# First cross attention: the fetches of the heads' sums spread over the last three rounds

## The diff under test

In round 14 (`h == XH - 2`) the sums of heads 8, 9 and 10 are fetched, behind that round's first row of maxima and the second half of the last keys. In round 15 those of heads 11, 12 and 13 are fetched, now ahead of the weights of head 14 (before, the six fetches of heads 8 to 13 stood behind the weights). Heads 0 to 3 stay where they were, behind the first row of round 15. Heads 4 to 7 are fetched right behind the last row of maxima, ahead of the store and the spreading of the last weights, where they stood behind both. The waits on the stores of sums are split in the same way. Work, sizes and the other engines' programs are the same.

```diff
                 if h < XH - 1:
                     load_stack(h + 1, 0)
                     load_q(h + 1)
+                if h == XH - 1:
+                    sp.wait_ge(o_stored[1], 16 * (XH // 2 - 1))
+                    for n in range(XHA + 3, XH - 2):
+                        load_nd(n)
                 if h > 0:
                     spread_weight(h - 1)
-                if h == XH - 1:
-                    sp.wait_ge(o_stored[0], 16 * (XH // 2 - 1))
-                    sp.wait_ge(o_stored[1], 16 * (XH // 2 - 1))
-                    for n in range(XHA, XH - 2):
-                        load_nd(n)
                 stack_negmax(NS * h)
...
                 else:
                     sp.wait_ge(scores, XST * (XN - 2))
                     for n in range(XHA // 2):
                         load_nd(n)
+                if h == XH - 2:
+                    sp.wait_ge(o_stored[0], 16 * (XH // 2 - 1))
+                    sp.wait_ge(o_stored[1], 16 * (XH // 2 - 2))
+                    for n in range(XHA, XHA + 3):
+                        load_nd(n)
...
             load_nd(XH - 2)
             stack_negmax(XN - 1)
+            for h in range(XHA // 2, XHA):
+                load_nd(h)
             store_weight(XH - 1)
             spread_weight(XH - 1)
-            for h in range(XHA // 2, XHA):
-                load_nd(h)
```

## The computation

```python
def _L0_xattn_ref(qkv, y):
    N_HEADS = 16
    bs, width, length = qkv.shape          # 1, 256, 512
    ch = width // N_HEADS                  # 16
    q = qkv.reshape(bs * N_HEADS, ch, length)
    k = v = y.reshape(bs * N_HEADS, ch, -1)
    scale = 1.0 / math.sqrt(math.sqrt(ch))
    weight = jnp.einsum('bct,bcs->bts', q * scale, k * scale)
    weight = jax.nn.softmax(weight, axis=-1)
    a = jnp.einsum('bts,bcs->bct', weight, v)
    return a.reshape(bs, -1, length)
...
x = x + _L0_xattn_ref(_layernorm(x, axis=-1), ctx_2048)
```

## The kernel as it stood

| what | value |
|---|---|
| timed runs, median (lowest to highest) | 1447.28 us (1446.05 to 1448.35) |
| profiled execution, its own time | 1461.28 us |
| its span in the trace | 1459.5 us |
| busy: PE, DVE, ACT, POOL | 96%, 79%, 65%, 9% |
| PEclk in slices 17 and 18 of 40 (from 620 to 693 us) | 8 and 6 tenths |
| last matmul of the first cross attention | about 698 us |

### Profiler output for the unedited kernel

How to read it: one execution, slowest core, us unless ns; L and a number is a source line. 1 busy time by engine, 2 the same in 40 slices (tenths; PEclk the granted TensorE clock), 3 DMA queues, 4 the chain that set the end, 5 groups by cost and what they waited for, 6 DMA issues and landing times. The chain is left out here.

```text
span 1459.5 us, 27413 instructions
## 1 busy us (share of the span) xinstructions
PE 1398.2 (96%) x10740; PEld 847.7 (58%) x10740; DVE 1154.7 (79%) x1672; ACT 945.0 (65%) x1770; POOL 138.2 (9%) x171
## 2 busy tenths in 40 slices
PE   3999999999999999999899899999989889999998
PEld 2433333333333333333457899999978664568998
DVE  5999999999999999984587566666658447887665
ACT  1588888888888888876284455545533631785553
POOL 4122222212111222110000000000000000000000
PEclk9999999999999999986999999999999999999999
DMA  7644665554555444462204645554445523104540
GB/s 176 146 109 99 167 151 123 120 142 108 123 122 114 113 110 96 79 93 40 87 1 181 238 174 180 198 182 172 173 172 246 231 103 128 66 1 159 191 177 37
DMA packets 46338, 194.50 MB, mean 133 GB/s; under 512 B 16985, under 2 KB 17409, under 8 KB 34177
## 3 DMA queue, kind: packets, MB, share of 16 engines
q1 hardware_dynamic: 46032, 192.77, 44.9%
q10 hardware_dynamic: 192, 0.20, 0.1%
HBM read 167.69 MB, written 21.83 MB: 130 GB/s over the span
## 5 line engine op out<-in xcount | busy, mean ns | idle before, releaser
L526 DVE TENSOR_REDUCE pm<-bank 128x1 f32<-128x1024 f32 x512 | 621.2, 1221 | 24.6 <-PE bank L607 19.1
L585 ACT ACTIVATE probs<-bank 128x512 f32<-128x512 f32 x1024 | 554.6, 598 | 112.3 <-PE bank L626 105.1
L607 PE MATMUL bank<-kst,qst 48*128 48x512 f32 x1024 | 375.1, 457 | 22.1 <-DMA qst<-qsplit 20.4
L626 PE MATMUL bank<-qst,kst 52*128 52x512 f32 (+1 forms) x1024 | 378.6, 458 | 2.9 <-DMA qst<-nscratch 2.0
L643 PE MATMUL bank<-probs,vext 128*32 128x256 f32 x3968 | 324.8, 400 | 0.0
L626 PEld LDWEIGHTS bank<-qst,kst 52*128 52x128 f32 (+1 forms) x1024 | 155.0, 189 | 219.2 <-ACT probs L585 188.5
L1292 PE MATMUL bank<-e_xhi,e_hi 128*128 128x256 f32 (+1 forms) x784 | 223.5, 285 | 5.0 <-DVE e_lo L1227 4.5
L1292 PE MATMUL bank<-e_xhi,e_lo 128*128 128x256 f32 (+1 forms) x784 | 223.2, 285 | 0.0
L1292 PE MATMUL bank<-e_xlo,e_hi 128*128 128x256 f32 (+1 forms) x784 | 223.2, 285 | 0.0
L643 PEld LDWEIGHTS bank<-probs,vext 128*32 128x32 f32 x3968 | 79.0, 109 | 185.7 <-issue 96.3
L607 PEld LDWEIGHTS bank<-kst,qst 48*128 48x128 f32 x1024 | 151.5, 189 | 29.6 <-DMA qst<-qsplit 20.4
(11 more groups left out here) (220 smaller groups left out, 1521.0 us busy)
## 6 DMA issues: line engine op xcount, KB each, us to landing
raw<-wall SPq DMA_DIRECT2D x34, 1536.0 KB, 6.6
kst<-kscratch SPq DMA_DIRECT2D x192, 128.0 KB, 4.5
raw<-wall SPq DMA_DIRECT2D x10, 2304.0 KB, 8.5
kscratch<-ksplit SPq DMA_DIRECT2D x15, 1024.0 KB, 4.6
kraw<-ctx_rows SPq DMA_DIRECT2D x16, 512.0 KB, 6.3
vraw<-ctx_vt SPq DMA_DIRECT2D x16, 512.0 KB, 7.2
ctxT<-ctxT SPq DMA_DIRECT2D x8, 1024.0 KB, 11.6
nat<-ctx_chunks SPq DMA_DIRECT2D x6, 1024.0 KB, 21.6
```

Of the source, the lines that this page charges most:

```text
L526: nc.vector.tensor_reduce(pm[:, h % 2, r % 4, c:c + 1], bank[:, 2 * (r % 2):2 * (r % 2) + 2, :], AX.XY, ALU.max).then_inc(pre_reduced, 1)
L585: nc.scalar.activation(probs[:, (XST * k + n) % PR, :], bank[:, S_BANK[k][n], :], ACT.Exp, scale=XSCALE).then_inc(probs_ready, 1)
L607: ins = nc.tensor.matmul(bank[:, 2 * (r % 2) + j, :], qst[64 * j:64 * j + KR, h, tt * P:tt * P + P], kst[64 * j:64 * j + KR, h % 2, c * 51 ...
L626: nc.tensor.matmul(bank[:, S_BANK[k][n], :], kst[64 * j:64 * j + rows, h % 2, m * P:m * P + P], qst[64 * j:64 * j + rows, h, :], start=Tru ...
```

## Measured

The edit hardly moved the run time (-0.39%).

| what | before | after |
|---|---|---|
| timed, median (lowest to highest) of 18 | 1447.32 us (1444.6 up; one outlier of 4515.4) | 1442.28 us (1440.64 to 1445.1) |
| profiled execution, its own time | 1461.28 us | 1442.28 us |
| its span | 1459.5 us | 1440.5 us |

The ratio after to before is 0.9961, with a 95% interval of 0.9946 to 0.9976: faster by 0.4%, 5.0 us. (All ratios here leave out executions more than 1.5% above the fastest of their kernel.) A ratio is not the quotient of the two medians, so the two can differ: by 0.9961 it would be 5.6 us, by the medians it is 5.0. The profiled executions differ by 19 us, almost four times as much. That gap between 19 and 5 is what had to be explained.

What follows compares the result with a forecast made beforehand. TensorE was taken to set the pace, fed by the rows of maxima, VectorE and ScalarE. Removing 1.5, 8.5 and 5 us, together 15 us, from the timed 1447.28 us gave 1432 us, range 1428 to 1446.

Steps and rivals of the forecast that it cites:

- the price of the missed row: Last two rounds of the first cross attention: 1.5 us of TensorE waiting, 8.5 us and 5 us at lower clock; sum 15 us.
- the row was late, and why: Round 15: the store of maxima queues behind six 256 KB fetches, so its loads are issued 5.4 us later.
- the clock falls behind such a wait: After TensorE idles 1.51 us in round 15, its clock falls from 2.4 to 1.2 GHz until about 681 us.
- The tail term: Stage end: with TensorE earlier, VectorE's work on late heads 4 to 7 would end last by some 4 us; removed.
- its doubt: Timed runs may never miss the rows, so their clock does not fall; only the 4 us are left: 1443 us.
- the terms for the row: Round 15 and after: 1.5 us wait, 8.5 us from 664 us back to 644, 5 us to 683; 15 us.
- The rival on the slower side: Three fetches in round 14 delay its row beyond 2.4 us slack; 20 us longer at 1.2 GHz, 1456 us; slower: chance 0.06.

## Afterwards

### Why the prediction missed

**The main cause of the 5 us is the tail of the stage.** The 5 us are the difference of the medians, 1447.32 and 1442.28 us. In an ordinary execution of the kernel before, VectorE waited for the fetches of heads 4 to 7, which stood in SyncE's program behind the store and the spreading of the last weights. They landed at 676.65 us, and 8.6 us of additions, a reciprocal and an update ended at 685.2 us, 2.5 us behind TensorE's last sums (682.7 us). With these four fetches moved ahead of the weights, and nothing else, the kernel took 1443.22 us against 1446.9 (ratio 0.9964, 0.9944 to 0.9984), 3.7 us of the 5. With everything but that move it took 1445.73 us (0.9982, 0.9963 to 1.0001), 1.2 us.

**The step that failed: the price of the missed row.** In round 15 TensorE waits for a row of maxima that comes late. The forecast took 15 us off for that: 1.5 us of waiting, 8.5 us and 5 us for the half clock that followed, for 37 us. These numbers came from one profiled execution of 1461.28 us, and they were taken off the timed median of 1447.28 us, which hardly held them. Profiled again, the unchanged kernel had a span of 1444.5 us, not 1459.5: TensorE missed the row by 1.19 us, and the granted clock stayed at 2.4 GHz. So the term was mis-sized: not 15 us but about 1.2 us in the ordinary execution. For the profiled execution of 1461.28 us itself it was about right: there TensorE's last sums came 62.4 us after the row's store, in the kernel after 46.1 us. Of the 15 us between the two traces of the unchanged kernel, 12.3 lie between that store and the next stage's first fetch (65.8 against 53.5 us). Of 74 timed executions of the kernel before (one of 4515 us apart), 9 took 1454 us or more and one took 1460 or more; the execution that the forecast rested on, at 1461.28 us, is longer than all of them. The granted clock averaged over an execution goes with its time: 0.985 to 0.989 in the seven of the nine for which it is on record, 0.994 to 0.996 in those under 1447 us. Why one execution falls and another doesn't is not shown.

**That the row was late, and why, was right.** The row's store was queued behind six fetches of 256 KB and the weights, so that its loads followed it after 5.0 to 5.4 us, in the three traces with the six fetches together (two of the kernel before, one with only the tail changed), and after 6.9 us with two transfers more; with the fetches spread it was 1.43 us (1.44 in one trace). The Trainium skill says of this on the page "DMA: Bandwidth & Descriptors", under "Queues, rings and completion order", that on each DMA engine the descriptors of one issuing engine's queue are consumed in ring order; by that rule the small store comes up on a DMA engine only after what SyncE had issued to it before, and these times agree.

**That the clock falls behind such a wait was right as a mechanism, wrong as a certainty.** In the four traces in which TensorE waited for the row, for 1.19, 1.47, 1.51 and 3.31 us, the clock stayed, fell for about 10 us, fell for 37 us and fell for about 14 us. With the row made 2.1 us later the median rose by 13.5 us, to 1460.75 us, the executions scattering over 24 us. The Trainium skill calls the number of matmuls at the lower clock at a kernel's start "run-variable" for one and the same kernel ("TensorE: Matmul & The Clock Gate", Part 1, "What's actually happening"). Here the time at the lower clock in the middle of a stage varied in the same way: 0 and 37 us in two executions of the kernel before.

**The tail term was about right and was undervalued.** The forecast said that with TensorE earlier the old order would end last by some 4 us. With only the fetches of heads 8 to 13 spread, VectorE's chain ended 3.1 us behind TensorE's last sums (685.60 against 682.55 us), and moving heads 4 to 7 was worth 3.7 us by the medians. The forecast also named as its doubt a world in which only the tail is gained, 1443 us. The measured 1442.28 us is close to that number, but in part by luck: its condition was that timed runs never miss the row, and the ordinary execution did miss it, by 1.19 us. The gap of 14 us between the profiled and the timed runs of before, near the 15 us of the terms for the row, was the sign for it. The profiled execution of the kernel after took 1442.28 us, its median, so profiling as such did not cost 14 us.

**The rival on the slower side did not happen.** The forecast feared that the three fetches put into round 14 would make that round's row late enough for TensorE to wait, and gave 1456 us for it. They delayed the row by 1.0 us (2.45 against 1.44 us from store to loads), less than its slack, and TensorE did not wait.

**How the 5 us add up.** Between the traces of an ordinary execution of before and of after, the next stage's first fetch moves from 688.73 to 684.80 us, 3.9 us: 1.3 us is the missed row (VectorE's last row of maxima comes at 654.91 against 653.65 us), and 2.7 us the tail. With only the fetches of heads 8 to 13 spread, the stretch from the row's store to that fetch is 52.7 us, against 53.5 us before and 49.5 us after: by this count the row is 0.7 us and the tail 3.2 us. From that fetch to the end both traces take the same, 755.8 and 755.7 us. The 1 us that the medians show beyond 3.9 us is the distance of the traced execution (1446.32 us) from the median of the kernel before; where a median execution loses it is not shown. A short fall of the clock behind the missed row would fit.

### What to carry to other kernels

When the profiled execution is a per cent slower than the timed ones, ask first whether it shows an event that most executions don't have, and take a second profile of the unchanged kernel before pricing a throttled stretch. At the end of a stage, compare the ends of all chains as they would be without the event: one that hides behind a disturbed engine (here VectorE, 0.6 us ahead of TensorE in the first trace) can be the one that ends last in ordinary runs. Put the transfers that a computation chain waits for ahead of those whose consumer has slack; here an exchange in the order of one queue was worth 3.7 us by the medians.

### What the runs showed of the hardware

A single idle time of about 1.5 us (1.47 and 1.51 us) in a TensorE that was busy without a gap before it was followed by a fall of the granted clock from 2.4 to 1.2 GHz in two traces, for 10 and for 37 us, while one of 1.19 us was not in a third. One trace for each length does not tell whether the length or chance decided. In the trace of 37 us the profile has TensorE busy for 34.66 us of the 35 from 646 to 681 us, at a clock of 0.50. A stretch at the lower clock was also seen in the ordinary trace of before at the end of the stage: TensorE stood still from its last sums at 682.7 us to beyond 688 us, and the clock of the window from 684 to 688 us was 0.54:

```profile
684.00:688.00 4.00, 0.00 (x0) 0.00 (x0) 3.79 (x9) 0.00 (x0) 0.00 (x0) 0.54 0.00 0
```
